# Half of the logits of a soft mixture of experts moved into the weight phases of a graph attention kernel

**Profile.** The page is one execution under the profiler, slowest core; times in us unless marked ns, Lnnn a source line. Parts: engine busy times, 40 slices in busy tenths (PEclk is TensorE's granted clock), DMA queues, the critical chain, the costliest instruction groups (busy, mean ns, idle before and its releaser), DMA issues.

```text
span 2431.9 us, 22068 instructions
## 1 busy us (share of the span) xinstructions
PE 1781.8 (73%) x9066; PEld 797.7 (33%) x9066; DVE 808.0 (33%) x1357; ACT 496.3 (20%) x705; POOL 332.8 (14%) x263
## 2 busy tenths in 40 slices
PE   5994777779999888776676666676666776765666
PEld 4652443446565444222122122122222222221122
DVE  6998999974324222110110011011111111100102
ACT  1222888883511112010010010010010010000000
POOL 1122677772420000000000000000000000000000
PEclk8997888888999998888889888988898888877987
DMA  5001211111140300699999999999999999999997
GB/s 160 1 1 30 77 54 49 52 58 41 30 115 1 156 0 1 256 425 425 425 424 425 425 425 425 425 422 425 425 411 425 425 415 425 425 414 425 425 424 295
DMA packets 125188, 649.65 MB, mean 267 GB/s; under 512 B 9832, under 2 KB 12916, under 8 KB 125087
## 3 DMA queue, kind: packets, MB, share of 16 engines
q1 hardware_dynamic: 123431, 645.87, 65.5%
q10 hardware_dynamic: 1656, 2.37, 0.4%
HBM read 640.37 MB, written 3.98 MB: 265 GB/s over the span
## 4 chain that ended last, share of the span: by engine, by line
DMA 46%; PE 29%; DVE 6%; ACT 4%; issue 3%; SPq 1%; POOL 1%; DVEq 0%; ACTq 0%
DMA arena<-in_L_ffn_w_dram 45%; PE ps L1687 6%; PE ps L1500 5%; PE ps L1655 5%; PE ps L1550 5%; PE ps L1411 2%; PE ps L1462 2%; DVE arena L1037 1%; ACT ps L657 1%; DVE ps L996 1%; SPq L470 1%; ACT arena L648 1%; DMA arena<-row_dram 1%; PE ps L1578 1%; PE ps L1615 1%
## 5 line engine op out<-in xcount | busy, mean ns | idle before, releaser
L1655 PE MATMUL ps<-arena 128*32 128x512 f32 x2304 | 342.8, 740 | 231.9 <-DMA arena<-in_L_ffn_w_dram 229.8
L1687 PE MATMUL ps<-arena 128*32 128x384 f32 x3072 | 354.4, 617 | 194.8 <-DMA arena<-in_L_ffn_w_dram 194.8
L1411 PE MATMUL ps<-arena 125*97 125x313 f32 x640 | 229.8, 507 | 56.6 <-DVE arena L1037 52.7
L1265 DVE SCALAR_TENSOR_TENSOR arena<-ps,arena 125x384 f32<-125x384 f32 x160 | 98.9, 618 | 507.7 <-PE ps L1615 505.5
L1687 PEld LDWEIGHTS ps<-arena 128*32 128x32 f32 x3072 | 107.9, 132 | 425.9 <-DMA arena<-in_L_ffn_w_dram 246.8
L529 POOL TENSOR_TENSOR arena<-arena 125x626 f32<-125x626 f32 x160 | 221.3, 1407 | 63.9 <-ACT arena L648 46.0
L1655 PEld LDWEIGHTS ps<-arena 128*32 128x32 f32 x2304 | 76.9, 127 | 451.0 <-DMA arena<-in_L_ffn_w_dram 261.4
L571 POOL COPY arena<-arena 128x384 f32<-128x384 f32 x14 | 8.3, 622 | 1177.2 <-PE ps L1655 1050.5
L1210 DVE RECIPROCAL arena<-ps 128x1 f32<-128x1 f32 x8 | 1.3, 168 | 505.5 <-PE ps L1578 505.5
L1411 PEld LDWEIGHTS ps<-arena 125*97 125x97 f32 x640 | 114.4, 192 | 156.8 <-DVE arena L1037 64.5
L657 ACT ACTIVATE ps<-arena 125x626 f32<-125x626 f32 x160 | 124.6, 779 | 75.6 <-DVE arena L1037 56.9
(11 more groups left out here) (222 smaller groups left out, 1535.4 us busy)
## 6 DMA issues: line engine op xcount, KB each, us to landing
arena<-in_L_ffn_w_dram SPq DMA_DIRECT2D x384, 1536.0 KB, 15.9
arena<-in_x_dram SPq DMA_DIRECT2D x2, 3360.0 KB
arena<-al_dram SPq DMA_DIRECT2D x16, 313.0 KB, 4.0
arena<-row_dram SPq DMA_DIRECT2D x16, 312.5 KB, 3.8
arena<-row_dram SPq DMA_DIRECT2D x16, 273.4 KB, 4.4
out_dram<-arena SPq DMA_DIRECT2D x5, 672.0 KB
arena<-in_L_ffn_phi_dram SPq DMA_DIRECT2D x1, 3072.0 KB, 29.0
arena<-in_L_gnn_W_dram ACTq DMA_DIRECT2D x6, 384.0 KB, 10.8
```

The source lines that it names most:

```text
L1411: last = m.matmul(OUTB[:, f, :], H1[:, k, b % HEADS, :], PR[u % 3][:, HS2 * f:HS2 * f + HS2], start=(k == 0), stop=(k == NT - 1))
L1655: last = m.matmul(ps[32 * q:32 * q + 32, j, :], XGS[:, k, q, PSLOT * b:PSLOT * b + 32], RG[slot][:, q, 512 * j:512 * j + 512], start=(u == ...
L1687: last = m.matmul(ps[32 * q:32 * q + 32, 3 + f, 0:HALF], HTS[:, 2 * k + j, q, PSLOT * b:PSLOT * b + 32], RG[slot][:, q, D * j + HALF * f:D ...
```

**Old kernel.**

| | before |
|---|---|
| median of 3 runs | 2429.97 us |
| the profiled execution's own time | 2434.23 us |
| its span in the profile | 2431.9 us |
| PE busy | 1781.8 us (73%) |
| DVE busy | 808.0 us (33%) |
| ACT busy | 496.3 us (20%) |
| weight transfers: 384 of 1536 KB, in the chain that ended last | 45% of the span |
| mean granted clock of TensorE | 0.877 |

**Reference program.**

```python
x = x + gnn(layernorm(x), edge_index, ...)      # two graph attention layers, 1250 nodes x 768
xn = layernorm(x)                               # what follows is the part that is changed
phi_n = phi * rsqrt(sum(phi * phi, axis=0) + 1e-6)     # 64 experts x 16 slots x 768
logits = einsum('md,npd->mnp', xn, phi_n)       # 1250 nodes x 1024 slots
D = softmax(logits, over nodes)                 # dispatch: each slot mixes the nodes
C = softmax(logits, over all 1024 slots)        # combine: each node mixes the slots
Xs = einsum('md,mnp->npd', xn, D)
h = layernorm(Xs) * ln_g + ln_b
h = gelu(einsum('npd,ndh->nph', h, w1) + b1)    # w1: 64 x 768 x 1536
Ys = einsum('nph,nhd->npd', h, w2) + b2         # w2: 64 x 1536 x 768
out = x + einsum('sd,ms->md', Ys, C)
```

**Patch.** The logits loop makes only the slots of groups 0 to 3 (columns 0 to 511). For groups 4 to 7 each tile is centred and transposed again in phases 3 to 5, and its product, its two maxima and its exponential sums are made there, one tile in three uses. The dispatch sums of groups 1 to 3 stay in phases 0 to 2, those of groups 4 to 7 go to phases 6 to 9. The combine of groups 0 to 6 is spread over phases 10 to 15, at two parts a use up to phase 13 and up to three in 14 and 15. Slots of memory are given out anew for the groups' inputs and results, and waits follow the new order. The normalised slots of a half (`PH[0]`, `PH[1]`) replace `PHT`.

```diff
-DEFER = ST - 1
-TURNED = {DEFER + g: g for g in range(6)}
-TURNED.update({DEFER + 7: 6, DEFER + 8: 7})
+SUMS = {0: 1, 1: 2, 2: 3, 6: 4, 7: 5, 8: 6, 9: 7}
+LATE = {(3, 1): 0, (3, 4): 1, (3, 7): 2, (4, 0): 3, (4, 3): 4, (4, 6): 5, (4, 9): 6, (5, 0): 7, (5, 3): 8, (5, 6): 9}
+LATE_END = (5, 9)
+FG = ST // 2
+XSLOT = (1, 1, 3, 1, 6, 3, 1, 3)
+YSLOT = (2, 0, 4, 7, 6, 2, 0, 4)
+NPART = 2 * NT
+PARTS = {}
+_n = 0
+for _q in range(10 * 2 * KD + 2, 16 * 2 * KD):
+    _m = min(_n + (2 if _q < 14 * 2 * KD else 3), _n - _n % NPART + NPART, (ST - 1) * NPART)
+    PARTS[divmod(_q, 2 * KD)] = (_n, _m)
+    _n = _m
+assert _n == (ST - 1) * NPART
...
-        PHT = at(PHT_OFF, KD, SLOTS)
-        XG = [at(PHT_OFF + D * r, KD, 128) for r in range(4)]
-        YS = [at(PHT_OFF + D * (4 + r), D) for r in range(4)]
-        XSW = YS[3]
+        PH = [at(PHT_OFF + KD * 512 * r, KD, 512) for r in range(2)]
+        XG = [at(PHT_OFF + D * r, KD, 128) for r in XSLOT]
+        YS = [at(PHT_OFF + D * r, D) for r in YSLOT]
+        XSWS = [at(PHT_OFF + D * r, D) for r in (0, 5)]
...
-                a.copy(L[:, i, :].rearrange("p (a n) -> p a n", n=512), ps[0:NP, 2 + 2 * (i % 2):4 + 2 * (i % 2), :]).then_inc(l_stored, 1)
-
-            def slot_sum(i):
-                act.wait_ge(rm_ready, i + 1)
-                if i >= 1:
-                    act.wait_ge(ce_ready, i)
-                a.activation(JUNK, L[:, i, :], ACT.Exp, bias=RM[:, i:i + 1], accum_out=RS[:, i:i + 1]).then_inc(ce_ready, 1)
+                a.copy(L[:, i, 0:512], ps[0:NP, 2 + i % 2, :]).then_inc(l_stored, 1)
...
+            def late_by_feature(i):
+                act.wait_ge(xcT_psum, NT + i + 1)
+                act.wait_ge(l_psum, NT + i)
+                for f in range(2):
+                    last = a.copy(XCT2[:, 3 * f:3 * f + 3, :], ps[:, 5 + f, 0:375].rearrange("p (a b) -> p a b", b=NP))
+                last.then_inc(xcT_ready, 1)
+
+            def late_logits(i):
+                act.wait_ge(l_psum, NT + i + 1)
+                a.copy(L[:, i, 512:SLOTS], ps[0:NP, 7, :]).then_inc(l_stored, 1)
+
+            def slot_sum(i):
+                act.wait_ge(rm_ready, i + 1)
+                for f in range(2):
+                    if i or f:
+                        act.wait_ge(ce_ready, 2 * i + f)
+                    a.activation(JUNK, L[:, i, 512 * f:512 * f + 512], ACT.Exp, bias=RM[:, i:i + 1], accum_out=RSH[:, i, f:f + 1]).then_inc(ce_ready, 1)
...
+            def late_centred(i):
+                dve.wait_ge(xcT_psum, NT + i)
+                v.tensor_scalar(XC2, X2[:, i, 0:D], MV[:, i, 0:1], RSTD[:, i:i + 1], ALU.subtract, ALU.mult).then_inc(xc_ready, 1)
+
+            def slot_max(i):
+                dve.wait_ge(l_stored, NT + i + 1)
+                c.step(v.tensor_reduce(RM[:, i:i + 1], L[:, i, :], AX_X, ALU.max))
+                v.tensor_scalar(RM[:, i:i + 1], RM[:, i:i + 1], -1.0, None, ALU.mult).then_inc(rm_ready, 1)
+
+            def late_node_max(i):
+                dve.wait_ge(lT_psum, NT + i + 1)
+                v.tensor_reduce(CMX[:, :, i:i + 1].rearrange("p a o -> p (a o)"), PSW(late_bank(i), FG, NP), AX_X, ALU.max).then_inc(cm_taken, 1)
+
+            def late_end():
+                dve.wait_ge(cm_taken, 2 * NT)
+                dve.wait_ge(xcT_psum, 2 * NT)
+                c.step(v.tensor_reduce(CMN, CMX, AX_X, ALU.max))
+                v.tensor_tensor(DIAG2, IDENT.unsqueeze(1).to_broadcast([128, FG, 128]), CMN.unsqueeze(2).to_broadcast([128, FG, 128]), ALU.mult).then_inc(diag_ready, 1)
+                dve.wait_ge(ce_ready, 2 * NT)
+                c.step(v.tensor_tensor(RS, RSH[:, :, 0], RSH[:, :, 1], ALU.add))
+                c.step(v.reciprocal(RI, RS))
+                dve.wait_ge(cmb_stored, 2)
...
-                for f in range(2):
-                    for k in range(KD):
-                        last = m.matmul(ps[0:NP, 2 + 2 * (i % 2) + f, :], XCT[i % 2][:, k, :], PHT[:, k, 512 * f:512 * f + 512], start=(k == 0), stop=(k == KD - 1))
+                for k in range(KD):
+                    last = m.matmul(ps[0:NP, 2 + i % 2, :], XCT[i % 2][:, k, :], PH[0][:, k, :], start=(k == 0), stop=(k == KD - 1))
                 last.then_inc(l_psum, 1)
 
             def turn_l(i):
                 pe.wait_ge(l_stored, i + 1)
-                if i >= 1:
-                    pe.wait_ge(cm_taken, i)
-                for k in range(ST):
-                    last = m.transpose(PSW(6, ST, NP)[:, k, :], L[:, i, 128 * k:128 * k + 128], IDENT[0:NP, 0:NP])
+                if i >= 2:
+                    pe.wait_ge(cm_taken, i - 1)
+                for k in range(FG):
+                    last = m.transpose(PSW(6 + i % 2, FG, NP)[:, k, :], L[:, i, 128 * k:128 * k + 128], IDENT[0:NP, 0:NP])
...
+            def late_flip(i):
+
+                pe.wait_ge(xc_ready, NT + i + 1)
+                pe.wait_ge(xcT_ready, NT + i)
+                if i == 0:
+                    pe.wait_ge(xg_ready, FG)
+                for k in range(KD):
+                    last = m.transpose(ps[:, 5 + k // 3, NP * (k % 3):NP * (k % 3) + NP], XC2[:, 128 * k:128 * k + 128], IDENT[0:NP, 0:NP])
+                last.then_inc(xcT_psum, 1)
+
+            def late_product(i, blocks):
+
+                if blocks[0] == 0:
+                    pe.wait_ge(xcT_ready, NT + i + 1)
+                    pe.wait_ge(l_stored, NT + i)
+                    pe.wait_ge(phn_ready, 2 * KD)
+                for k in blocks:
+                    last = m.matmul(ps[0:NP, 7, :], XCT2[:, k, :], PH[1][:, k, :], start=(k == 0), stop=(k == KD - 1))
+                if blocks[-1] == KD - 1:
+                    last.then_inc(l_psum, 1)
+
+            def late_turn(i):
+
+                pe.wait_ge(l_stored, NT + i + 1)
+                pe.wait_ge(cm_taken, NT + i)
+                for k in range(FG):
+                    last = m.transpose(PSW(late_bank(i), FG, NP)[:, k, :], L[:, i, 512 + 128 * k:512 + 128 * k + 128], IDENT[0:NP, 0:NP])
+                last.then_inc(lT_psum, 1)
+
             def beside(p, u):
 
                 b = 0 if p % 2 else 3
-                if u == 0 and 1 <= p <= DEFER:
-                    flip(p)
-                if p < DEFER and 1 <= u <= NT:
+                if u == 0 and p - 1 in SUMS:
+                    flip(SUMS[p - 1])
+                if p in SUMS and 1 <= u <= NT:
                     if u == 1:
-                        pe.wait_ge(dsc_ready, p + 1)
-                    sums(p + 1, b, u - 1)
-                if u == 1 and p in TURNED:
-                    turn_c(TURNED[p], b)
-                if u >= 2 and parts_of(p):
-                    part(TURNED[p], 2 * u - 4)
-                    part(TURNED[p], 2 * u - 3)
+                        pe.wait_ge(dsc_ready, SUMS[p])
+                    sums(SUMS[p], b, u - 1)
+                i, r = late_at(p, u)
+                if r == 0:
+                    if i >= 1:
+                        late_turn(i - 1)
+                    late_flip(i)
+                if r == 1:
+                    late_product(i, range(0, KD // 2))
+                if r == 2:
+                    late_product(i, range(KD // 2, KD))
+                if (p, u) == LATE_END:
+                    late_turn(NT - 1)
+                if (p, u) == (LATE_END[0], LATE_END[1] + 1):
+                    pe.wait_ge(diag_ready, 2)
+                    m.matmul(ps[0:NP, 1, :], ONES[:, 0:NP], DIAG2.rearrange("p a b -> p (a b)"), start=True, stop=True).then_inc(cmb_psum, 1)
+                n0, n1 = parts_at(p, u)
+                for n in range(n0, n1):
+                    part(n // NPART, n % NPART)
+                e = turn_at(p, u)
+                if e is not None:
+                    turn_c(e, b)
...
+            def clear(p):
+
+                pe.wait_ge(xs_taken, sums_by(p))
+                if turned_by(p):
+                    pe.wait_ge(ctc_ready, turned_by(p))
+                late = sum(q <= p - 1 for q, u in LATE)
+                if LATE_END[0] >= p - 1 >= 3:
+                    pe.wait_ge(cm_taken, NT + (late if p - 1 == LATE_END[0] else late - 1))
+                if p - 1 == LATE_END[0]:
+                    pe.wait_ge(cmb_stored, 2)
```

More of the change, by code:

```diff
@@ L254, in gnn_ffn @@
         XCT = [at(FW + 1536 + 750 * s, KD, NP) for s in range(2)]
-        JUNK = at(FW + 3456, SLOTS, parts=NP)
-        DIAG = at(FW + 3456, ST, 128)
+        DIAG = at(FW + 3456, FG, 128)
         SQ = [at(FW + KD * 128 * s, KD, 128) for s in range(2)]
@@ L269, in gnn_ffn @@
         NRR = at(FW + 5088, KD, PSLOT)
-        ONES = at(FW + 6464, 128)
-        CMX = at(FW + 6592, ST, NT)
-        CMN = at(FW + 6672, ST)
+        XC2 = at(FW + 4992, D, parts=NP)
+        JUNK = at(FW + 4992 + D, 512, parts=NP)
+        DIAG2 = at(FW + 4992, FG, 128)
+        XCT2 = at(FW + 3456, KD, NP)
+        CMX = at(SM + 690, FG, NT)
+        CMN = at(SM + 730, FG)
+        RSH = at(SM + 736, NT, 2, parts=NP)
+        ONES = at(SM + 760, 128)
         assert FW + 6272 + D <= SM
```

(138 more changed lines are left out.)

41 lines of the change are left out of this document (15 added, 26 removed).

**Effect.** The edit saved 3.4% of the run time.

The changed kernel takes 2347.16 us, the median of 4 runs (2342.95 to 2351.22), against 2431.17 us for the kernel before: a ratio of 0.9657 (95% interval 0.9644 to 0.967), or 84.0 us less. The profiled execution took 2350.17 us, with a span of 2348.3 us.

A forecast was written before the change was run, and what follows sets the result against it. The logits loop bounds the kernel before the weights run, the weight stream from phase 0 on. Loop (76 us) and stage end (some 3) start phase 0 about 79 us earlier: 2430 - 79 - 1 (stream) = 2350 us, range 2338 to 2366.

The forecast's parts named there:

- The loop should become TensorE's own: Logits loop: centring no longer waits for slot maximum and exp sums, so TensorE alone sets about 6.5 us a tile.
- The loop's size: Logits loop: 6.7 us a tile with some products at the slower clock; ten tiles take 67 us instead of 143, 76 less.
- The end of the stage: After the logits loop: store, transposes and maximum at half width and no wait for exp sums give some 3 us.
- Late work under the stream: Phases 3 to 5: late tiles add about 65 us of PE work; PE goes from about 60 to 67 of 90 us.
- its spreading may give back the 1 to 2 us lost: Weight stream: spreading the combine may recover 1 to 2 us lost in stretches at 418 GB/s; counted as 1 us.
- the three slots ride over the phase ends: Phase ends: with PE under the stream, the three ring slots of weights carry the stream across; no loss counted.
- No denser than before: Combine: at 2 or 3 parts a use it is no denser than in the kernel before.
- The feared other side: Phases from 3 on: late tiles' in-order waits and moved combine hold ring slots, over 6 us in each of 13; slower, chance 0.03.

**Why the prediction was right.**

The prediction, 2350 us with a range of 2338 to 2366, held: 2347.16 us was measured. The main cause is what it named. The logits loop lies ahead of the weight stream, which can't go on past its three filled slots until phase 0 starts, and it went from 142.9 us (814.20 to 957.09) to 62.1 us (813.20 to 875.26). So phase 0 started 86.4 us earlier (989.87 to 903.45), and the stream behind it, which fixes the rest of the time, kept its length to 2.9 us (1442.0 to 1444.9).

Point by point:

- **"The loop should become TensorE's own."** It did. The change does two things to the loop, and each was run alone. Centring moved ahead of the slot maximum in the kernel before, and nothing else, gave 2404.47 us where the kernel before took 2429.40: 24.9 us less, with tiles 11.8 instead of 14.3 us apart. About 5 us of this is clock: three later products of 12.0 us went back to 10.3 once TensorE no longer waited. It was the maximum alone that held the centring; the exponential sums, which the prediction named beside it, stayed in the loop of that run. The whole change with a maximum over the early 512 logits put back before the centring gave 2373.22 us: 56.2 us less than before, with tiles 8.3 us apart. The two gains add up to 81.1 us; the changed kernel measured beside them gave 78.9. So some 30% of the gain is a wait that needed no work to be moved, and 70% is product, transposes, maximum and store that now lie under the stream.
- **The loop's size.** Forecast were 6.7 us a tile and 76 us less. Measured were 6.2 us and 80.8 us less. The term was too small by about 5 us in two ways: an allowance for products at the slower clock was made, and in the steady loop none ran so (granted clock 1.00 from 820 to 870 us); and the six transposes take 0.64 us when TensorE doesn't wait ahead of them, not 0.86.
- **The end of the stage.** Forecast 3 us less; from the last product's end to the first dispatch sum it went from 10.5 to 5.7 us, so 4.7 less.
- **Late work under the stream.** The prediction put TensorE at about 67 of 90 us in phases 3 to 5 (74%); 62.6 to 64.3 of 86 us were measured (73 to 75%). That this work costs nothing inside a phase was tested: with every late product made twice TensorE is busy 77 to 80 of 86 us and the stream keeps 424 to 425 GB/s. The time still rose by 6 to 10 us; in the profile it is the gap from phase 4 to 5 that grew, from 1.9 to 8.2 us.
- **The step that missed: "its spreading may give back the 1 to 2 us lost".** The sum has the stream 1 us shorter; it came out 2.9 us longer. Its gaps, all where an up phase turns into a down phase, went from about 5 to 8.3 us. The prediction said that "the three slots ride over the phase ends"; they do not quite. A slot holds two transfers of 1536 KB, 7.4 us at 425 GB/s, so three hold 22.2 us of the stream. A down phase can free its first slot only after the store of the hidden sums (the up phase's results), their transposes, the bias, the activation and a whole use. Where this way, from the landing of the last up weights, took 16.2 us, the stream ran on; at 19.1 us it lost 0.6 us, at 19.9 us 1.9, at 20.1 us 2.9, at 21.8 us 5.0, at 22.9 us 4.9 and at 24.1 us 8.2. The points scatter: the kernel before lost only some 1.4 us at 20.1 us.
- **What made the way longer.** Two things did. The first is work that the change put ahead of the store: a turn (the transposes of the next group's combine weights) and its two ScalarE copies (0.99 and 0.37 us) on the last use of phase 10, gap 4.9 us, and a late product on the last use of phase 4, gap 1.9 us. The old combine turned its weights at the second use of a phase, far from that end. The second is a last up use of 4.1 to 4.5 us instead of 2.78, at a lower clock. It made the three widest gaps of the kernel before and the other two of the changed one (0.9 and 0.6 us), and it differs from execution to execution. Moving the turns two uses earlier removed the gap from phase 10 to 11, and an exponential that thereby fell on the last use of phase 12 opened one there. Moving them one use earlier left neither in the way; the kernel then took 2344.05 us, and its widest gap, 2.9 us from phase 10 to 11, was of the second kind.
- **"No denser than before".** The prediction said this of the combine at two or three parts a use. It is true up to phase 13; in phases 14 and 15 three parts a use stand against two before. No harm of it was seen: from phase 14 to 15 the changed kernel has no gap over 0.2 us.

The two misses in the sum partly cancel: 86 us instead of 79 ahead of the stream, some 3 us lost instead of 1 gained in it. That the time came within 3 us of the forecast is in part luck. The feared other side, in which ring slots are held up by over 6 us in each of 13 phases, is the mechanism that was found, but at two phase changes, with 4.9 and 1.9 us.

What stays open: how much a clean schedule of the phase ends is worth. The gaps add up to 8 us, but variants of 3 us can't be told apart by times that scatter from 2343 to 2351 us. The late product in the last use of phase 4 was not moved, so its gap is put down to it by the order of the timeline and by the growth when it was made twice. Why the last up use runs at the lower clock in some phases and not in others isn't shown either.

**What to carry to other kernels.**

Ahead of a transfer-bound stretch, each microsecond of the loop counts in full; before moving its work, look in the chain of waits for an engine that waits for a result it does not need yet, since an order swap of two instructions gave 24.9 us here where the whole change gave 78.9. Under the stream, side work is nearly free until it stands between the last use of one phase and the first freed buffer of the next; measure that way from landing to freed slot (16 us was covered by three slots of 7.4 us, 20 us lost 1 to 3 us) and put nothing of the engines that carry it on the last use. When a schedule is shifted to clear one such place, list what the shift puts on the others.

**What the runs showed of the hardware.**

At the phase changes TensorE is idle for 3.46 us while VectorE adds the bias (1.76 us) and ScalarE activates (1.57 us), and the use behind it runs slower though its work is the same: 32 matmul records in 4.1 to 5.35 us instead of 2.79. In the changed kernel the granted clock was 0.57 in the 8 us from 1888 us and 1.00 in the next 8, so it moves between the half and the full level, 1.2 and 2.4 GHz. The Trainium skill, "TensorE: Matmul & The Clock Gate", Part 1, says that "the default state is throttled, and activity releases the throttle"; the trace agrees, with 5.25 us right behind the idle time (1890.61) and 2.79 us for the same matmuls one use later (1897.28). It hurts here because the slow use is the one whose end frees the ring slot, so the lower clock lengthens the very way that the ring has to cover.

The waits of the old logits loop cost clock as well: three of its ten products, beside the first, took 12.0 us instead of 10.3, at a granted clock of 0.86, and with the waits gone only the first was slow.

Between the store of the hidden sums and the activation ScalarE loads a table, in 1.28 us (line 877 in the timeline of the changed kernel, from 1881.93). The Trainium skill, "ScalarE activation tables: per-element evaluation and per-set limits", What a function is on this engine, gives 1283 ns for a load between functions of different sets, and the trace agrees. The load runs beside TensorE's transposes (1881.97 to 1884.81) and the chain of waits does not name it, so taking it away should win nothing at this place; that was not tried.
